# Two attention layers with post-norm: fewer stack transfers, earlier transposes, VectorE sums in the last batch, and reciprocal roots on GpSimd

### Which function is being tuned?

```python
def attn(x, w_in, b_in, w_out, b_out):                # 16 heads of 16
    x_proj = (x @ w_in.T + b_in).reshape(b, l, 16, -1)
    q, k, v = jnp.split(x_proj, 3, axis=-1)
    att = softmax(jnp.einsum('blhd,bmhd->blmh', q, k) / 4, axis=2)
    opt = jnp.einsum('blmh,blhd->blhd', att, v).reshape(b, l, d)   # the row sum of att times v
    return opt @ w_out.T + b_out

def ffn(x, ...):                                      # 16 heads of 64, 4 of them active per sequence
    dist = softmax(jnp.mean(x @ Wr + br, axis=1), axis=-1)
    idx = jnp.sort(top_k(dist, 4)[1], axis=-1)
    Qs, Ks, Vs = (gather(proj(W, bias), idx) for each of q, k, v)
    score = softmax(jnp.einsum('bhqd,bhkd->bhqk', Qs, Ks) / 8, axis=-1)
    O = jnp.einsum('bhqk,bhkd->bhqd', score, Vs)
    return O.transpose(0, 2, 1, 3).reshape(b, s, 256) @ Wo + bo

x = layernorm(x + attn(x))
x = layernorm(x + ffn(x))
```

### What was edited?

- The stack of a head, six levels each of q and k, is loaded with 6 transfers in place of 12; where q repeats a level, one transfer reads it with a broadcast.
- At the start the order of the units puts each chunk's transposes ahead of the projections of the chunk before it.
- In the last batch VectorE adds the products of bursts 1 to 3 to oacc straight from PSUM, in place of a copy on ScalarE and an add on GpSimd.
- Where GpSimd does the scaling (second norm, batches 0 to 2), it also does the root: a start value from the bits, and three Newton steps. The other norms stay with Ln and Exp on ScalarE.
- In plan(), TensorE's units with a key under 0 (batch 0's tiles and the input projections) cost 1.5 times as much, the load of a stack 3.0 in place of 7.2, and the new units have costs of their own. All engines' orders are made anew by it.
- Projections and row sums can be issued in several pieces by PARTS, which is empty: each is one piece.

```diff
+NEWTON = 3
+ROOT_START = float(0x5F3759DF)
+COLD = 1.5
+PARTS = {}
...
-    inputs += place([u for c in chunks for u in (("XT", 0, c), ("QP", 0, 0, c), ("KP", 0, 0, c))], -3, 1)
+    ahead = [("XT", 0, 0)]
+    for c in chunks:
+        ahead += [("XT", 0, c + 1)] * (c + 1 < NCH) + [("QP", 0, 0, c), ("KP", 0, 0, c)]
+    inputs += place(ahead, -3, 1)
...
+    for units in (main, inputs):
+        units[:] = [(spot, u) for spot, t in units for u in [("part", i) + t for i in range(PARTS.get(t[0], 1) - 1)] + [t]]
...
-            unit(sp("LS", b, hd), 7.2, after + ([pe("A", k // AH, (k % AH + 1) * HEAD_TILES - 1)] if k >= 0 else []), 2.5)
+            unit(sp("LS", b, hd), 3.0, after + ([pe("A", k // AH, (k % AH + 1) * HEAD_TILES - 1)] if k >= 0 else []), 2.5)
...
-                    reader[pe("V", *t)] = act("V", b, g, n // BURST)
+                    reader[pe("V", *t)] = (dve if n and b + 1 == B else act)("V", b, g, n // BURST)
...
-                unit(act("V", b, g, q), 0.62, [pe("V", b, g, q * BURST + BURST - 1)] + free)
-                if q:
+                after = [pe("V", b, g, q * BURST + BURST - 1)]
+                if q == 0 or b + 1 < B:
+                    unit(act("V", b, g, q), 0.62, after + free)
+                if q and b + 1 < B:
                     unit(pool("V", b, g, q), 1.2, [act("V", b, g, q), act("V", b, g, 0)])
+                elif q:
+                    unit(dve("V", b, g, q), 0.69, after + [act("V", b, g, 0)])
...
-        unit(act("LN", *t), 3.0, [dve(*t)])
-        unit(scale("NM", *t), 2.1 if scale is dve else 6.0, [act("LN", *t)])
+        root = act if scale is dve else pool
+        unit(root("LN", *t), 3.0, [dve(*t)])
+        unit(scale("NM", *t), 2.1 if scale is dve else 4.9, [root("LN", *t)])
...
-                start(n, now, cost[n] + switch)
+                start(n, now, cost[n] * (COLD if key < 0 else 1) + switch)
...
-        HEAD_DMAS = 12
+        HEAD_DMAS = 6
...
-                    for side, which in ((0, Q_LEVEL), (1, K_LEVEL)):
-                        for g, lv in enumerate(which):
-                            sp.dma_start(stack[g * AD:(g + 1) * AD, k % 2, side, :],
-                                         qk_dram[b, side, h, lv, r * AD:(r + 1) * AD, :]).then_inc(stack_in[k % 2], 16)
+                    rows = qk_dram[b, :, h, :, r * AD:(r + 1) * AD, :]
+                    for at, n in ((0, 3), (3, 2), (5, 1)):
+                        into = lambda side: stack[at * AD:(at + n) * AD, k % 2, side, :]
+                        lv = Q_LEVEL[at]
+                        sp.dma_start(into(0), rows[0, lv:lv + 1].to_broadcast([n, AD, L])).then_inc(stack_in[k % 2], 16)
+                        sp.dma_start(into(1), rows[1, 0:n]).then_inc(stack_in[k % 2], 16)
...
-        def scale_rows(eng, i, steps):
+        def newton(eng, i, steps, done, last):
...
+                elif kind == "LN":
+                    i, base = norm_no[at], (nth[n] - 1) * ROOT_STEPS
+                    pool.wait_ge(var_ready, i + 1)
+                    if i >= 2:
+                        pool.wait_ge(n_ready[i % 2], i // 2)
+                    pool.tensor_scalar(rstd[:, i % 2, :].bitcast(I32), var[:, i % 2, :].bitcast(I32), -0.5, ROOT_START,
+                                       ALU.mult, ALU.add).then_inc(newt_pool, 1)
+                    for k in range(NEWTON):
+                        pool.wait_ge(newt_pool, base + 4 * k + 1)
+                        newton(pool, i, newt_pool, base + 4 * k + 1, root_pool if k + 1 == NEWTON else newt_pool)
                 elif kind == "NM":
-                    scale_rows(pool, norm_no[at], newt_pool)
+                    pool.wait_ge(root_pool, nth["POOL", "LN", *at])
+                    scale_rows(pool, norm_no[at])
...
+                elif kind == "V":
+                    b, g, q = at
+                    dve.wait_ge(pv_done, step_no(b, g, (q + 1) * BURST - 1))
+                    dve.wait_ge(part_ready, nth["ACT", "V", b, g, 0])
+                    dve.wait_ge(oacc_ready, sum_no(b, g, q) - 1)
+                    dve.tensor_tensor(oacc[:, g % 2, :], bank(held["PE", "V", b, g, q * BURST][0]), oacc[:, g % 2, :],
+                                      ALU.add).then_inc(oacc_ready, 1)
```

More of the change, by code:

```diff
@@ L129, in fill @@
     def fill(tag, us, banks, after, read_by):
-        name = ("PE",) + tag
-        unit(name, us, after)
-        banks_of[name], reader[name] = banks, read_by
+        parts = PARTS.get(tag[0], 1)
+        for i in range(parts):
+            name = ("PE",) + (("part", i) if i + 1 < parts else ()) + tag
+            unit(name, us / parts, after if i == 0 else [])
+            banks_of[name] = banks if i == 0 else 0
+            if i == 0:
+                reader[name] = read_by
     pe = lambda *t: ("PE",) + t
@@ L235, in plan @@
             fill(("R", b, g), 0.75, 1, [pool("D", b, g)], dve("R", b, g))
-            unit(dve("R", b, g), 0.68, [pe("R", b, g), pool("V", b, g, BURSTS - 1)])
+            unit(dve("R", b, g), 0.68, [pe("R", b, g), (pool if b + 1 < B else dve)("V", b, g, BURSTS - 1)])
     for i, (k, b, c) in enumerate(norms):
@@ L308, in plan @@
                     held[n] = pick(banks_of[n])
+                    held[n[:1] + n[3:] if n[1] == "part" else n] = held[n]
                     free.difference_update(held[n])
@@ L446, in build @@
         ln_ready, rstd_ready = sem("ln_ready"), sem("rstd_ready")
-        newt_pool, newt_dve = sem("newt_pool"), sem("newt_dve")
+        newt_pool, root_pool, newt_dve = sem("newt_pool"), sem("root_pool"), sem("newt_dve")
         n_ready = [sem("n_ready_even"), sem("n_ready_odd")]
@@ L460, in build @@
         N_CONST = 5
-        HEAD_DMAS = 12
+        HEAD_DMAS = 6
         LEVEL_STEPS = 4
         BN_STEPS = 2
-        NEWTON_STEPS = 4
+        ROOT_STEPS = 4 * NEWTON
         COMB_STEPS = 6
@@ L469, in build @@
         order, held, freed, planned = plan()
-        fill_no = {n[1:]: i + 1 for i, n in enumerate(n for n in order["PE"] if n in held and n[1] != "V")}
+        fill_no = {n[1:]: i + 1 for i, n in enumerate(n for n in order["PE"] if n in held and n[1] not in ("V", "part"))}
         nth = {}
@@ L495, in build @@
         norm_no = {t: i for i, t in enumerate(norms)}
-        nth_norm = [nth[e, "NM", *t] - 1 for t in norms for e in ("DVE", "POOL") if (e, "NM", *t) in nth]
         a_no = lambda b, j: b * A_TILES + j + 1
@@ L505, in build @@
         part_no = lambda b, g, q: group_no(b, g) * BURSTS + q + 1
-        assert all(nth[n] == part_no(*n[2:]) for n in order["ACT"] if n[1] == "V")
+        assert all(nth[n] == part_no(*n[2:]) for n in order["ACT"] if n[1] == "V" and n[2] + 1 < B)
         sum_no = lambda b, g, q: group_no(b, g) * (BURSTS - 1) + q
         assert all(nth[n] == sum_no(*n[2:]) for n in order["POOL"] if n[1] == "V")
+        first_sum = sum_no(B - 1, 0, 1) - 1
+        assert all(nth[n] + first_sum == sum_no(*n[2:]) for n in order["DVE"] if n[1] == "V")
         read_by = {("ACT", "XT"): xT_ready, ("ACT", "KP"): k32_ready, ("ACT", "A"): exp_done, ("ACT", "OT"): oT_ready,
-                   ("ACT", "X1"): x1T_ready, ("ACT", "FK"): fk_ready, ("ACT", "T"): probs_ready, ("ACT", "M"): frows_ready, ("ACT", "V"): part_ready,
+                   ("ACT", "X1"): x1T_ready, ("ACT", "FK"): fk_ready, ("ACT", "T"): probs_ready, ("ACT", "M"): frows_ready, ("ACT", "V"): part_ready, ("DVE", "V"): oacc_ready,
                    ("DVE", "VP"): v_new_ready, ("DVE", "QP"): q32_ready, ("DVE", "FQ"): fq_ready, ("DVE", "FV"): fv_ready,
@@ L636, in split_levels @@
             eng.tensor_tensor(level(2), rest, level(1), ALU.subtract).then_inc(steps, 1)
-        def scale_rows(eng, i, steps):
-            s, done = i % 2, nth_norm[i] * NEWTON_STEPS
-            r, v, n = rstd[:, s, :], var[:, s, :], newt[:, s, :]
-            eng.wait_ge(rstd_ready, i + 1)
+        def newton(eng, i, steps, done, last):
+            r, v, n = rstd[:, i % 2, :], var[:, i % 2, :], newt[:, i % 2, :]
             eng.tensor_tensor(n, r, r, ALU.mult).then_inc(steps, 1)
@@ L648, in scale_rows @@
             eng.wait_ge(steps, done + 3)
-            eng.tensor_tensor(r, r, n, ALU.mult).then_inc(steps, 1)
-            eng.wait_ge(steps, done + 4)
+            eng.tensor_tensor(r, r, n, ALU.mult).then_inc(last, 1)
+        def scale_rows(eng, i):
+            s = i % 2
             for t in range(TPC):
@@ L755, in _, with pieces, project_rows @@
             pe.wait_ge(wT_read, 3)
-            def project_rows(banks, rowsT, w):
-                for t in range(TPC):
+            def pieces(kind, piece, count):
+                parts = PARTS.get(kind, 1)
+                return range(count * piece // parts, count * (piece + 1) // parts)
+            def project_rows(kind, piece, banks, rowsT, w):
+                for t in pieces(kind, piece, TPC):
                     for cc in range(KC):
@@ L763, in project_rows @@
                                          start=(cc == 0), stop=(cc == KC - 1))
```

(39 more changed lines are left out.)

### Where does the old version spend its time?

The page is one execution under the profiler, slowest core; times in us unless marked ns, Lnnn a source line. Parts: engine busy times, 40 slices in busy tenths (PEclk is TensorE's granted clock), DMA queues, the critical chain, the costliest instruction groups (busy, mean ns, idle before and its releaser), DMA issues.

```text
span 4084.8 us, 41654 instructions
## 1 busy us (share of the span) xinstructions
PE 3616.2 (89%) x13992; PEld 1329.7 (33%) x13992; DVE 3287.2 (80%) x3352; ACT 3098.1 (76%) x5069; POOL 1662.8 (41%) x1115
## 2 busy tenths in 40 slices
PE   7888888778999999788999999788999999599997
PEld 3233223223333333323333332323333322343443
DVE  7888888988989898888989898888989898543442
ACT  5888888886888889786888889786888889423333
POOL 3122332100445555400445545401445545437776
PEclk7777777678999999878999999778999999799998
DMA  5122221110000000210000000210000000100000
GB/s 159 67 75 67 83 75 62 57 45 16 16 16 19 21 21 26 67 38 16 16 16 19 26 16 26 73 33 16 16 16 25 21 16 19 53 9 1 11 11 11
DMA packets 117192, 142.62 MB, mean 35 GB/s; under 512 B 33394, under 2 KB 100466, under 8 KB 116978
## 3 DMA queue, kind: packets, MB, share of 16 engines
q1 hardware_dynamic: 116978, 139.95, 11.0%
HBM read 89.55 MB, written 50.33 MB: 34 GB/s over the span
## 4 chain that ended last, share of the span: by engine, by line
PE 47%; DVE 29%; ACT 17%; issue 5%; POOL 2%; SPq 1%; DMA 0%; POOLq 0%; DVEq 0%; ACTq 0%
DVE nmax L1083 18%; ACT ps L920 14%; PE ps L796 8%; PE ps L886 8%; PE ps L858 7%; PE ps L761 7%; PE ps L873 7%; DVE smax L1162 6%; PE ps L775 6%; POOL facc L720 2%; PE ps L876 2%; PE ps L769 1%; PE ps L894 1%; ACT probs L990 1%; DVE st L1062 1%
## 5 line engine op out<-in xcount | busy, mean ns | idle before, releaser
L920 ACT ACTIVATE ps<-ps,nmax 128x1024 f32<-128x1024 f32 x2048 | 2233.0, 1094 | 388.4 <-DVE nmax L1083 365.6
L1083 DVE TENSOR_REDUCE nmax<-ps 128x1 f32<-128x1024 f32 x2048 | 2379.4, 1216 | 135.2 <-PE ps L796 122.5
L796 PE MATMUL ps<-stack 96*128 96x512 bf16 x4096 | 1350.6, 436 | 237.0 <-ACT ps L920 149.4
L720 POOL TENSOR_TENSOR facc<-facc,probs 128x1024 f32<-128x1024 f32 x448 | 1051.2, 2346 | 550.9 <-ACT probs L990 528.8
L1162 DVE TENSOR_REDUCE smax<-ps 128x2 f32<-128x1024 f32 x512 | 616.5, 1220 | 261.3 <-PE ps L858 260.9
L796 PEld LDWEIGHTS ps<-stack 96*128 96x128 bf16 x4096 | 298.2, 102 | 1411.0 <-ACT ps L920 939.2
L990 ACT ACTIVATE probs<-ps 128x1024 f32<-128x1024 f32 x512 | 524.0, 1024 | 229.1 <-PE ps L876 227.8
L858 PE MATMUL ps<-fk,fq 64*128 64x512 f32 x2048 | 571.0, 650 | 41.4 <-ACT ps L920 38.1
L873 PE MATMUL ps<-fq,fk 64*128 64x512 f32 x2048 | 545.7, 609 | 29.0 <-ACT ps L920 27.9
L886 PE MATMUL ps<-probs,vals 128*64 128x512 f32 x2048 | 506.9, 608 | 5.0 <-ACT probs L990 4.5
L920 ACT ACTIVATION_READ_ACCUMULATOR ps<-ps,nmax 128x1 f32 x2048 | 417.0, 204 | 0.0
(11 more groups left out here) (117 smaller groups left out, 1985.5 us busy)
## 6 DMA issues: line engine op xcount, KB each, us to landing
stack<-qk_levels SPq DMA_DIRECT2D x768, 64.0 KB, 2.2
qk_levels<-fk SPq DMA_DIRECT2D x64, 384.0 KB, 2.6
probs<-in_L_attn_x SPq DMA_DIRECT2D x16, 512.0 KB, 3.8
res<-in_L_attn_x SPq DMA_DIRECT2D x16, 512.0 KB, 4.0
v_rows<-vals SPq DMA_DIRECT2D x16, 512.0 KB, 2.6
vrows<-v_rows SPq DMA_DIRECT2D x16, 512.0 KB, 3.4
x_rows<-y SPq DMA_DIRECT2D x16, 512.0 KB, 2.9
res<-x_rows SPq DMA_DIRECT2D x16, 512.0 KB, 3.9
```

Source lines behind the costliest of these rows:

```text
L720: pool.tensor_tensor(total, total, probs[:, slot, :], ALU.add).then_inc(facc_ready, 1)
L796: last = pe.matmul(bank(banks[i]), stack[0:SK, hd % 2, 0, t * P:(t + 1) * P], stack[0:SK, hd % 2, 1, col:col + CH], start=True, stop=True)
L920: act.activation(src, src, ACT.Exp, bias=nmax[:, b % 2, half, t, hd:hd + 1], scale=-1.0, accum_out=esum[:, b % 2, half, t, hd:hd + 1]).the ...
L1083: dve.tensor_reduce(nmax[:, b % 2, half, t, hd:hd + 1], two_banks(banks), AX.XY, ALU.min).then_inc(min_ready, 1)
```

### What were the times without the change?

| | before |
|---|---|
| median of three runs | 4086.33 us (4085.86 to 4088.03) |
| the profiled execution's own time | 4086.6 us |
| its span in the trace | 4084.8 us |
| TensorE busy | 3616.2 us (89%) |
| VectorE busy | 3287.2 us (80%) |
| ScalarE busy | 3098.1 us (76%) |
| GpSimd busy | 1662.8 us (41%) |
| mean granted clock of TensorE | 0.887 |

### What did the forecast say?

TensorE was taken as nearly full (381 of 400 us among scores) and setting the pace in the last batch. Roots 25, start 6 and last batch 5 sum to 36 us less: 4050 us, range 4018 to 4082, 0.78 for faster.

### What happened to the run time?

Slower: a run takes 0.86% more time than it did.

| | before | after |
|---|---|---|
| median of four runs, us | 4086.81 | 4123.06 (4114.05 to 4125.34) |
| ratio, 95% interval | | 1.0086 [1.0073, 1.0098] |
| span of the profiled execution, us | 4084.8 | 4122.3 |
| ScalarE busy, us | 3098.1 | 3059.8 |
| VectorE busy, us | 3287.2 | 3316.6 |

The kernel became 36 us slower. ScalarE does 38 us less, and TensorE's clock is even higher on average. Two lines of the windows answer to the earlier trace rows; the stretches are moved by the 27 and 37 us that the kernel is late there.

The account below looks back on a forecast made before the run.

Parts of the forecast that it names:

- reorder all engines; I put this at zero, with 10 us of scatter: All engines: the new cold cost and other costs change the orders, counted as zero with 10 us of scatter.
- Six issues of about 0.5 us fewer bring the first head's stack some 3 us earlier: At the start: fewer transfer issues bring the first stack some 3 us earlier; with the three waits 6 us.
- Taking twelve roots from ScalarE frees 37 us there and wins two thirds of it, 25 us: Second norm: twelve of 32 roots go to GpSimd, taking 37 us from ScalarE's stream; two thirds counted, 25 us.
- the roots hold up exponentials: Second norm's roots on ScalarE: they delay the tiles' exponentials and with them PSUM banks; the eight-bank ring hides a part.
- The strongest rival that the prediction named: Middle batches: exponentials' delay already hidden; new order and GpSimd's longer roots cost TensorE 1%, 4105 us; slower given 0.08.
- Transposing a chunk ahead takes out three waits of 1.03 us: At the start: three waits for ScalarE's copy, about 1.03 us each, go; with the fewer issues 6 us.
- With the adds on VectorE GpSimd's adds of 1.26 us and a wait of 2.46 us go away: 5 us: Last batch, last group and a half: GpSimd's product adds of 1.26 us and one 2.46 us wait go, 5 us.

### Why was the prediction wrong?

The forecast was 4050 us, faster; the kernel took 4123.06 us against 4086.81, 0.86% slower. The main cause is batch 0's tiles, which run alone with the input projections: the new order of TensorE's work, made by the new costs in plan(), costs 23 us (with the old costs alone put back the kernel took 4100.07 us). The six merged transfers of a stack make 13 us (with twelve put back alone it took 4109.97 us), of which the traces place 9 at the first stack. With both put back it took 4088.98 us. The moved roots cost another 13 us (alone in the kernel before: 4100.09 us), and what the rest of the change gains does not cover that.

**The new costs "reorder all engines; I put this at zero, with 10 us of scatter".** This step failed most. The simulation in plan() now multiplies the cost of TensorE's units in batch 0's tiles and the input projections by 1.5. With this factor alone (twelve transfers, old cost of a load) the kernel took 4106.06 us, 17.1 us more than without it. The simulation then puts two projections fewer ahead of the first tile and sets each of the others alone behind five or six tiles. VectorE takes the minima of these 512 tiles, 1.22 us each. It stood idle ahead of them for 42.7 us in place of 8.0, and waited 22.9 us less for projections of v. The factor is nearer to the measured clock (0.72 of full speed from tile 64 to 511 before, a factor of 1.4), and the order that came of it was still slower.

**"Six issues of about 0.5 us fewer bring the first head's stack some 3 us earlier."** The sign was wrong. The issues were costed and the landing was not. Twelve issues took 5.4 us and the six 4.1, so that they saved 1.3 us and not 3. No run shows which engine moved which row. It hurts only the first head, for which TensorE waits 17.5 us with its projections moved behind the tiles; the others are loaded a head ahead, as predicted.

**Taking twelve roots from ScalarE frees 37 us there and wins two thirds of it, 25 us.** The term is wrong, and its sign too: with the roots alone moved the kernel took 4100.09 us, 13.3 us more. The size of the root on ScalarE was right: two table loads of 1.28 us, which agrees with the page "ScalarE: Activation LUTs" of the Trainium skill, section "What ACT_TABLE_LOAD costs" (1283 ns). ScalarE's busy time fell by 31.5 us. The step that failed is that the roots hold up exponentials. VectorE works on the norm itself just ahead of it (an add of 1.22 us, statistics of 1.41 us and more) and makes no minimum there, and the next entry in ScalarE's list is the copy of a burst's products, which are not ready any earlier. With the root gone ScalarE was idle for 4.69 us in its place, and the next exponential started 0.25 us earlier; at nine places in the kernel it waited for products where it had not before, 42.2 us in all. Counting ScalarE's busy time into TensorE's path without asking what ScalarE would do next was the error.

**What the roots cost** was not foreseen in its form. The strongest rival that the prediction named, the new order together with GpSimd's longer roots holding back the sums, gave a time on the right side (4105 us) and had the new order in it. But it put the loss into the middle batches and down to the root's length. With six Newton steps in place of three a root takes GpSimd 6.95 us in place of 3.58, and the kernel took 4098.65 us, not more. The time goes in two short stretches of each middle batch, 4.2 us together, where the same matmuls in the same order run at half clock. The first begins in sixteen row sums of one column each, which start 0.4 us earlier than before; the second begins just behind the next sixteen, some 90 us on. With three steps another 2.8 us went at half clock ahead of the last batch; with six, and in the changed kernel, they did not. It is shown that the loss in the middle batches is clock and that it comes with the moved roots, with three and with six steps. With the roots plan() also moved nine product adds on GpSimd ahead of the norm's scaling, and no run separates the two. Why so small a shift makes the clock fall there is not settled.

**Transposing a chunk ahead takes out three waits of 1.03 us.** This held: with order and transfers undone the first exponential came 4.6 us earlier, and 4.2 us were kept to the end of batch 0.

**With the adds on VectorE GpSimd's adds of 1.26 us and a wait of 2.46 us go away: 5 us.** Half of this held. Behind the last score the changed kernel gains 2.5 us, which is two such adds out of GpSimd's chain. The wait did not go away: it grew to 4.13 us, about the old wait, the add of 1.26 us and the 0.37 us behind it together, because the broadcast behind it waits for the reciprocals of the row sums in any case. With order and transfers undone the kernel gained 6.4 us from the last batch's 33rd score to the end, but 3.9 of them among the scores, where the granted clock was 0.99 and before 0.97; the changed kernel took 2.5 us longer there than before. That the larger gain agrees with the forecast is luck.

The account in medians, us: the order 23.0, the transfers 13.1, the roots 13.3, the chunk ahead and the last batch about -11 (the run with order and transfers undone is 2.2 above before, of which the roots alone are 13.3). That makes 38; 36.3 were measured. The parts overlap by a few us. Some 4 us each of the transfers and of the last part lie in the last batch, among whose scores the granted clock differed between 0.97 and 0.99 even for kernels with the same lists; no run shows why.

### What carries over to other kernels?

Before work is taken off an engine, look at what stands next in its list and what that waits for: if it is not ready any earlier, the time is free already. When small transfers are merged, look at the leading dimension of the merged one and at its landing in the trace, not at the number of issues. When an order is made by a simulation, a changed cost is a new order: compare the two lists and time the cost alone, also when the new cost is the truer one.

### What did the runs show of the hardware?

TensorE's clock fell to half while the engine had hardly paused: it was busy for 14.65 us of a 15 us stretch in which the mean granted clock was 0.77, and its one listed pause, of 0.35 us, stands in the kernel before as well, where the clock stayed at 2.4 GHz. What ran as it fell were sixteen matmuls of one column, 2.42 us in all. Started 0.41 us later, the same sixteen took 1.95 us and the clock stayed. In the profiled run of every kernel with the roots on GpSimd the fall came at the same work in each middle batch.

In batch 0's tiles a higher clock went with a longer time: from tile 64 to tile 511 the mean granted clock was 0.72 before (621 us) and 0.85 after (630 us). So a higher clock did not make these tiles faster; VectorE stood idle more ahead of its minima there.
